# Score products of a graph-attention stage over 128 rows of the array instead of 28

**Profile.** The page is one execution under the profiler, slowest core; times in us unless marked ns, Lnnn a source line. Parts: engine busy times, 40 slices in busy tenths (PEclk is TensorE's granted clock), DMA queues, the critical chain, the costliest instruction groups (busy, mean ns, idle before and its releaser), DMA issues. The chain is left out here.

```text
span 6931.8 us, 99517 instructions
## 1 busy us (share of the span) xinstructions
PE 4904.5 (71%) x18579; PEld 3125.4 (45%) x18579; DVE 3888.2 (56%) x9359; ACT 2002.7 (29%) x6721; POOL 3640.9 (53%) x3555
## 2 busy tenths in 40 slices
PE   2369995799999999589355556577555565525991
PEld 1135553566666666456234444335344343423661
DVE  7999998677777777623544444432444444540005
ACT  0028884466666666222000000022000000001221
POOL 0478885455555555156377777710777777112004
PEclk9799997766556666589667766878666666657995
DMA  2000001433333336421333333321333333333213
GB/s 100 0 1 1 1 1 56 122 101 101 99 95 98 97 102 99 123 69 48 121 106 102 102 102 102 102 26 37 101 102 103 102 102 102 82 111 111 74 55 117
DMA packets 451024, 567.89 MB, mean 82 GB/s; under 512 B 198909, under 2 KB 346493, under 8 KB 450709
## 3 DMA queue, kind: packets, MB, share of 16 engines
q0 software_dynamic: 154144, 359.82, 19.7%
q1 hardware_dynamic: 245769, 155.79, 7.8%
q10 hardware_dynamic: 51052, 51.61, 2.2%
HBM read 474.21 MB, written 99.17 MB: 83 GB/s over the span
## 5 line engine op out<-in xcount | busy, mean ns | idle before, releaser
L1517 PE MATMUL conv_sum<-conv_sent,conv_oh 128*128 128x256 f32 x3328 | 1265.3, 546 | 1026.4 <-DMA conv_sent<-t_x,conv_few 621.8
L773 POOL DMA_INDIRECT conv_sent<-t_x,conv_few x1664 | 1623.7, 976 | 655.6 <-issue 465.5
L1517 PEld LDWEIGHTS conv_sum<-conv_sent,conv_oh 128*128 128x128 f32 x3328 | 861.4, 271 | 1429.9 <-DVE acc_conv L1536 983.8
L1536 DVE TENSOR_TENSOR acc_conv<-acc_conv,conv_sum 128x256 f32 x1664 | 700.8, 421 | 1186.0 <-PE conv_sum L1517 850.0
L858 POOL DMA_INDIRECT attend_rows<-t_h,attend_few x880 | 848.9, 965 | 685.2 <-ACT attend_wr L957 412.0
L957 ACT ACTIVATE attend_wr<-attend_rows,attend_wr 128x64 f32<-128x64 f32 x3520 | 863.1, 333 | 3.6
L918 PE MATMUL attend_ps_sum<-attend_wr,attend_oh 128*128 128x260 f32 x1760 | 855.7, 637 | 1.0 <-DVE acc_heads L1054 1.0
L271 POOL DMA_INDIRECT slots_dst<-sort_few x544 | 704.5, 1295 | 181.6 <-issue 156.0
L787 ACT COPY conv_few<-idx_d 128x4 int32 (+1 forms) x416 | 80.5, 193 | 2075.4 <-DMA conv_sent<-t_x,conv_few 2075.4
L509 PE MATMUL sort_acc<-sort_hot,sort_l 128*128 128x440 f16 x3128 | 647.8, 348 | 0.0
L918 PEld LDWEIGHTS attend_ps_sum<-attend_wr,attend_oh 128*128 128x128 f32 x1760 | 486.9, 305 | 223.7 <-issue 90.2
(11 more groups left out here) (433 smaller groups left out, 6322.7 us busy)
## 6 DMA issues: line engine op xcount, KB each, us to landing
attend_line<-locals SPq DMA_DIRECT2D x110, 256.0 KB, 3.5
conv_sent<-t_x,conv_few POOLq DMA_INDIRECT x1664, 2.8
experts_w<-in_L_ffn_w_dram SPq DMA_DIRECT2D x16, 1024.0 KB, 10.1
attend_rows<-t_h,attend_few POOLq DMA_INDIRECT x880, 2.8
slots_dst<-sort_few POOLq DMA_INDIRECT x544
slots_in<-zeros SPq DMA_DIRECT2D x1, 8192.0 KB
experts_x<-slots_in SPq DMA_DIRECT2D x8, 1024.0 KB, 5.9
slots_out<-experts_y POOLq DMA_DIRECT2D x8, 896.0 KB, 10.5
```

The lines of the kernel that those rows point to most:

```text
L773: pool.indirect_dma_start(out=ring[:, QUAD * h + k, :], out_offset=None, in_=table[:, :], in_offset=bass.IndirectOffsetOnAxis(ap=few[:, h, ...
L1517: pe.matmul(ps_sum[:, QUAD * (k % 2) + m, 0:D], oh[:, QUAD * k + m, :], sent[:, QUAD * k + m, :], start=True, stop=True).then_inc(scattere ...
L1536: dve.tensor_tensor(here, here, ps_sum[:, QUAD * (k % 2) + m, 0:D], ALU.add).then_inc(added, 1)
```

**Old kernel.**

| | before |
|---|---|
| median of 3 runs | 6925.19 us (6923.37 to 6947.17) |
| profiled execution: time, span | 6933.55 us, 6931.8 us |
| TensorE (PE) busy | 4904.5 us, 71% |
| weight loads (PEld) busy | 3125.4 us, 45% |
| VectorE (DVE) busy | 3888.2 us, 56% |
| ScalarE (ACT) busy | 2002.7 us, 29% |
| GpSimd (POOL) busy | 3640.9 us, 53% |
| mean granted TensorE clock | 0.744 of full speed |

**Reference program.**

```python
h = (x @ W).reshape(n, NHEAD, OUT_F)                  # 4 heads x 64
hl = jnp.sum(a_l * h, axis=-1)
hr = jnp.sum(a_r * h, axis=-1)
e = leaky_relu(hl[row] + hr[col], negative_slope=0.2)
e_max = segment_max(e, row, num_segments=n)
ee = jnp.exp(e - e_max[row])
denom = segment_sum(ee, row, num_segments=n)
msg = (ee / denom[row])[:, :, None] * h[col]
out_h = segment_sum(msg, row, num_segments=n)
```

**Patch.**

`keys` gets 128 rows instead of 28. GpSimd sets the whole of it to zero once at the start of the stage, and ScalarE waits for that before its loop. The copy from PSUM still writes the 28 rows with keys and codes, and the score products take all 128 rows of the selector and of `keys`. `KEYS` is 28, `P` is 128.

```diff
+    emptied = sem("emptied")
...
-        keys = sb("keys", [KEYS, 2, OCT * P], BF16)
+        keys = sb("keys", [P, 2, OCT * P], BF16)
...
         def _(pool):
+            pool.memset(keys[:, :, :], 0.0).then_inc(emptied, 1)
...
                     last = pe.matmul(ps_max[:, j % 2, h // 2, (h % 2) * 2 * P:(h % 2) * 2 * P + 2 * P],
-                                     c.sel[0:KEYS, h, :], keys[:, k % 2, j * 2 * P:(j + 1) * 2 * P],
+                                     c.sel[:, h, :], keys[:, k % 2, j * 2 * P:(j + 1) * 2 * P],
                                      start=True, stop=True)
...
         def _(act):
+            act.wait_ge(emptied, 1)
...
-                nc.scalar.copy(keys[:, k % 2, :], ps_key[0:KEYS, :]).then_inc(evicted, 1)
+                nc.scalar.copy(keys[0:KEYS, k % 2, :], ps_key[0:KEYS, :]).then_inc(evicted, 1)
```

**Outcome.** Change in run time: -2.5%.

The changed kernel takes 6764.43 us (median of 4 runs, 6759.09 to 6768.23) against 6936.06 us before (median of 4 runs); the ratio is 0.9753, with a 95% interval from 0.9728 to 0.9777. The profiled execution took 6759.09 us, with a span of 6757.3 us.

A forecast was written before the change was run, and what follows sets the result against it. TensorE, mostly at 1.2 GHz, was taken to bound the edge loop. Of 5.6 us a group, VectorE and GpSimd left at most 390 us; halved to 187 us, less a few microseconds for memset and wait: 6740 us, range 6600 to 6930.

The forecast's parts named there:

- the mechanism: Attention's edge loop: score products feeding only 28 rows keep TensorE's clock low; full rows could raise it, products costing the same at one clock.
- TensorE sets the pace before: Edge loop before the change: TensorE, busy 399.82 of 400 us at granted clock 0.62, bounds a group of 13.95 us.
- The step from 1.2 to 2.4 GHz throughout: Edge loop, per group: scatter products lose 4 x 0.96 us and score products 4 x 0.43 us, 5.6 of 13.95 us.
- The low clock doesn't come from idling: Edge loop: TensorE is granted 0.62 at full busy time, while the sort, just as busy with 128-row products, got 1.00.
- The rival forecast: Edge loop: the clock does not heed zero rows, only the memset shows, 6929 us; "same" was given 0.30.
- The bound after, 10.4 us of VectorE a group: Edge loop after the change: VectorE's busy time, 10.4 us a group, stops the gain at most 3.55 us a group.
- 390 us: Edge loop: the most that could be gained before VectorE and GpSimd stop it, 3.55 us x 110 groups.
- The other bound named: Edge loop after the change: GpSimd's busy time, 10.0 us a group, stops the gain along with VectorE's.
- The halving: Edge loop: TensorE waits for VectorE and its clock may fall again in part, so half is taken, 1.7 us a group, 187 us.
- A few microseconds: Ahead of the edge loop: the added cost of one memset of the key buffer and one wait.

**Why the prediction was right, and which of its terms were not.**

**The main cause.** The prediction had the mechanism right. The loop was bound by TensorE running mostly at 1.2 GHz while busy all the time; with the score products over 128 rows the clock granted in the loop rose from 0.61 to 0.92, and a group of eight tiles went from 13.8 to 12.3 us. What shows it: with everything of the change but the rows, the ratio to the kernel before was 0.9999 (0.9983 to 1.0016) at a clock of 0.61; with 64 rows (36 of them zeros) it was 0.9826 (0.9792 to 0.9859) at 0.69; with 128 rows 0.9753 (0.9728 to 0.9777) at 0.92. At either level the products themselves take the same time with 28 and with 128 rows (0.60 and 0.61 us for four, 1.03 and 1.01 us).

**TensorE sets the pace before.** Read from its busy time of 399.82 of 400 us, and borne out: a version of the kernel before that leaves out VectorE's one-hot comparison, 1.22 us in every group, took 6939.61 against 6947.52 us. The step from 1.2 to 2.4 GHz throughout was put at 5.6 us of a group for TensorE; its busy time fell by 4.3 us, from 13.9 to 9.6 us. The 5.6 us took every product to be at the lower level before and at the upper after, while 0.61 and 0.92 are both mixtures.

**The low clock doesn't come from idling.** Right. The sort is as busy and was granted 1.00, and after the change the loop idles more (312.40 busy of 400 us) at a higher clock. The rival forecast, that zero rows leave the clock alone and the time ends at 6929 us, fell. The Trainium skill, "TensorE: Matmul & The Clock Gate" (Part 1), lets the clock follow how busy the engine has been. By the profile's busy time the traces do not agree, and the measurement decides: full busy time went with 1.00 in the sort (500.00 of 500 us) and with 0.61 in the loop (1195.98 of 1200 us), and 0.92 came at 77.9% (935.22 of 1200 us).

**The bound after, 10.4 us of VectorE a group, was too small.** This is the term that failed. It took VectorE's busy time for its time. In the changed kernel VectorE is busy 970.40 of 1200 us, 10.0 us of a group (97.5 groups by 390 maxima), and the rest of the 12.3 us goes between its own steps: of 1200 - 970.40 = 229.6 us idle, 185.9 us stand in four lines of waits (78.8 + 53.8 + 28.7 + 24.6) that name its own previous instructions or nothing, and the list of its waits holds no line for another engine. The largest are ahead of the additions into the node sums; by the code each of these waits for the one before it, and for the sum that it adds, which no line names after the change, and reads a block number into a register; how the gap divides between these is not shown. These gaps were there before the change too (69.5 us of "issue", time in which the profile shows nothing that the engine waits for, ahead of the same additions), hidden under TensorE. With these gaps VectorE needs 10.0 + 185.9 / 97.5 = 11.9 us for a group, not much less than the measured 12.3 us, so about 110 x (13.8 - 12.3) = 165 us were to be had, not 390 us. That it is VectorE that stops the changed kernel was tried: with the same 1.22 us comparison left out of the loop the changed kernel took 6655.77 us, 109 us less, where the kernel before gained nothing by it. The other bound named, 10.0 us of GpSimd a group, held, at (763.8 + 223.2) / 97.5 = 10.1 us, and lies below VectorE's.

**The halving was right in size for a wrong reason.** The prediction halved its gain to 187 us because TensorE would wait for VectorE and its clock fall again in part. TensorE did wait, 109.7 us for the maxima alone in 1200 us, but the clock kept 0.92, and VectorE idled 1.7 us ahead of the maxima. Three groups on VectorE's timeline of the changed kernel, by the start of its other, 0.75 us comparison in four groups in a row, show that a fall need not cost anything:

```profile
2002.36 0.74 DVE L1019 TENSOR_SCALAR attend_oht<-attend_line,pidx 128x1024 f32<-128x1024 f16 x1
...
2014.56 0.75 DVE L1019 TENSOR_SCALAR attend_oht<-attend_line,pidx 128x1024 f32<-128x1024 f16 x1
...
2027.00 0.75 DVE L1019 TENSOR_SCALAR attend_oht<-attend_line,pidx 128x1024 f32<-128x1024 f16 x1
...
2039.39 0.74 DVE L1019 TENSOR_SCALAR attend_oht<-attend_line,pidx 128x1024 f32<-128x1024 f16 x1
```

The groups take 12.20, 12.44 and 12.39 us, though the clock was 0.57 from 2008 to 2012 us, in the first, 1.00 throughout the second, and 0.51 from 2032 to 2036 us, in the third: the length of a group hardly follows the clock. So a bound 1.9 us too low and a discount for a fall of the clock that cost next to nothing happened to cancel, and by this luck 6740 us was forecast where 6764.43 us came.

**The cost of the change itself.** A few microseconds were forecast for the memset and the wait. The memset takes 1.80 us, the first maximum starts 1.2 us later, and with the clearing and the wait alone the kernel took 6946.62 against 6947.52 us, which cannot be told apart.

**What to carry to other kernels.**

Where TensorE is busy all the time and yet granted less than full clock, compare the shapes of its products with those of a stretch that was granted more: here, zero rows that cost no time raised the clock of a whole loop, and the float32 products that were not touched gained most (TensorE's busy time on the sums went from 855.7 to 540.3 us, on the scores from 390.8 to 301.6 us). Before putting a number on such a gain, look for the next bound by the time between an engine's repeated steps, not by its busy time: here the gaps between dependent instructions were invisible as long as VectorE waited for TensorE, and became the bound when it did not. Leaving out one step of that engine in both kernels tells which of them it binds.

**What the hardware showed that was not expected.**

The granted clock did not follow the busy time: 0.61 at 99.7% busy with 28 rows, 0.69 at 97.7% (1171.81 of 1200 us) with 64, 0.92 at 77.9% with 128, with zeros in all the added rows, and 1.00 at 100% in the sort. The smaller share is itself a result of the higher clock, at which the same products end sooner, and not its cause. Only 28, 64 and 128 rows were tried, and by what means rows of zeros raise the clock no run shows. The clock moved between the two levels within a group, as the timeline of the kernel with 64 rows shows, where four score products took 0.60 us at 2003.19 us and 1.03 us at 2006.00 us; a value between 0.50 and 1.00 is a mixture.

The time does not follow the clock in proportion. From 0.61 to 0.69 a group went from 13.8 to 12.8 us, from 0.69 to 0.92 only to 12.3 us, where VectorE's sequence stops it.
